# First steps of a two-layer Mamba kernel: input and conv weights ahead of the other weights, TensorE on a cleared tile meanwhile, constants built early, dt rows gathered by two queues

## What was changed

The loads are put in another order: taps and input weights of layer 0, then x of pair 0 (a semaphore for each image), then the packed weights, w_dt, layer 1's weights and x of pair 1. VectorE waits for the first two loads only, folds layer 0's taps, and builds the constants before it folds layer 1. GpSimd clears a tile, and TensorE runs four f32 matmuls (128x128 weights, 512 columns) on it before the first convolution; the wait for the packed weights moves to the first dbl matmul. Of the six DMAs that gather the rows of dt for the first item, three are issued from ScalarE's queue. The first u = delta*x is made by VectorE instead of GpSimd. In the decay the table is asked for before the wait for u, in all items.

```diff
@@ -77,6 +77,7 @@
 LEAD = {"ahead": 1, "ahead_c": C_LEAD, "ahead_a": 2, "ahead_a2": 1, "ahead_b": 3}
 SP_LEAD = dict(LEAD, ahead_b=B_LEAD)
 SUM_LAG = 4
+WARM = 4
 def fills_prep(kind, pair, at=None):
@@ -163,7 +164,7 @@
     load = lambda pair, slot: [(slot, "load", ROWS, pair, 0)]
     z_jobs = lambda fills, them: [x for x in fills if (x[1] in ("z", "gate")) == them]
-    now, later = load(0, -2) + load(1, -1) + [(CONSTANTS, "constants", ROWS, 0, 0)], []
+    now, later = [(CONSTANTS, "constants", ROWS, 0, 0)], []
     first = dict(PREP, xr=(0, 1, 2, 3, 4, 5), silu=(2, 3, 4, 5, 6, 7), dbl=(12, 13), z=LATER_Z)
     for s, name, kind, pair, i in fills_prep(ROWS, 0, first):
         if name in ("z", "gate"):
@@ -280,7 +281,7 @@
         s_sel, s_w, s_const, s_nega = sem("sel_made"), sem("weights_in"), sem("constants_ready"), sem("a_made")
-        s_taps, taps_in = sem("taps_folded"), sem("taps_in")
+        s_taps, taps_in, conv_in, s_warm = sem("taps_folded"), sem("taps_in"), sem("conv_weights_in"), sem("warm_tile_cleared")
         b_ready, b_used, b_made = sem("b_ready"), sem("b_used"), sem("b_made")
         b_spread = [sem(f"b_spread_{i}") for i in range(B_RING)]
         a_in_psum = sem("a_in_psum")
@@ -294,7 +295,7 @@
             "set_ready")}
         u_done = sem("u_done_rows")
         gated_done = {k: sem(f"gated_done_{k}") for k in (ROWS, BWD)}
-        x_loaded = [sem(f"x_loaded_{i}") for i in range(2)]
+        x_loaded = [[sem(f"x_loaded_{i}_{b}") for b in range(2)] for i in range(2)]
         out_stored, logged, rstd_done, norm_done = sem("out_stored"), sem("logged"), sem("rstd_done"), sem("norm_done")
         affine_done, s_split, s_sums = sem("affine_done"), sem("w_dt_split"), sem("w_sums")
@@ -381,25 +382,28 @@
         @block.sync
         def _(sp):
             taps = lambda layer: wpack[0:C, _cols["taps", layer][0]:_cols["taps", layer][0] + TAPS * DI]
+            xr = lambda layer: wpack[0:C, _cols["w_xr", layer][0]:_cols["w_xr", layer][0] + DI]
+
+            def load_x(pair):
+                for b in range(2):
+                    sp.dma_start(source(ROWS, pair)[:, b, :], x[2 * pair + b]).then_inc(x_loaded[pair % 2][b], 16)
+
+            sp.dma_start(w_conv[:, 0, :, :], taps(0).rearrange("p (m c) -> p m c", m=TAPS)).then_inc(conv_in, 16)
+            sp.dma_start(a_ring[0:C, 0, 0:DI], xr(0)).then_inc(conv_in, 16)
+            load_x(0)
             sp.dma_start(wp[:, :], wpack[:, 0:NKEPT]).then_inc(s_w, 16)
-            sp.dma_start(w_conv[:, 0, :, :], taps(0).rearrange("p (m c) -> p m c", m=TAPS)).then_inc(s_w, 16)
-            for layer in range(2):
-                at = _cols["w_xr", layer][0]
-                sp.dma_start(a_ring[0:C, 0, layer * DI:(layer + 1) * DI], wpack[0:C, at:at + DI]).then_inc(s_w, 16)
-            sp.dma_start(w_conv[:, 1, :, :], taps(1).rearrange("p (m c) -> p m c", m=TAPS)).then_inc(taps_in, 16)
             sp.dma_start(ring[0:DT_ROWS, 0:2, 0:3 * P],
                          wpack[0:DT_ROWS, _cols["w_dt", 0][0]:].rearrange("p (l c) -> p l c", l=2)).then_inc(s_w, 16)
+            sp.dma_start(w_conv[:, 1, :, :], taps(1).rearrange("p (m c) -> p m c", m=TAPS)).then_inc(taps_in, 16)
+            sp.dma_start(a_ring[0:C, 0, DI:2 * DI], xr(1)).then_inc(taps_in, 16)
+            load_x(1)
             def job(name, kind, pair, i, unit):
                 if name == "load":
-                    dst = source(kind, pair)
-                    if pair > 1:
-
-                        if pair > 2:
-                            landed(sp, "z", ROWS, pair - 1, 4, 5)
-                        wait(sp, out_stored, 64 * (pair - 2))
-                    for b in range(2):
-                        sp.dma_start(dst[:, b, :], x[2 * pair + b]).then_inc(x_loaded[pair % 2], 16)
+                    if pair > 2:
+                        landed(sp, "z", ROWS, pair - 1, 4, 5)
+                    wait(sp, out_stored, 64 * (pair - 2))
+                    load_x(pair)
                 elif name == "bc_in":
                     slot = parity(kind, pair)
                     sp.wait_ge(K["c_cut"][kind], 2 * (pair + 1))
@@ -413,6 +417,8 @@
                     landed(sp, "dbl", kind, pair, 0, 1)
                     both = lambda dst: dst.rearrange("p (j t) -> p j t", j=2)
                     for q, (g, _) in enumerate(DT_TERMS):
+                        if ordinal[kind, pair] == 0 and q >= len(DT_TERMS) // 2:
+                            continue
                         sp.dma_start(both(dt_in[2 * RANK * q:2 * RANK * (q + 1), :]),
                                      parts3[B_ROWS:SPLIT_ROWS, :, g, :]).then_inc(K["dt_loaded"][kind], 16)
                     for g in range(3):
@@ -458,7 +464,9 @@
         @block.tensor
         def _(pe):
-            pe.wait_ge(s_w, 80)
+            pe.wait_ge(s_warm, 1)
+            for _ in range(WARM):
+                nc.tensor.matmul(bank[:, 0, :], xs[:, 2, 0:P], xs[:, 2, 0:HALF], start=True, stop=True)
             def pick(k, n):
@@ -543,13 +551,12 @@
                 layer = LAYER[kind]
                 k, j = i // 2, i % 2
                 if name == "xr_first":
-                    if i == 0:
-                        if kind == ROWS:
-                            pe.wait_ge(x_loaded[pair % 2], 32 * (pair // 2 + 1))
-                        else:
-                            pe.wait_ge(affine_done, 2 * (pair + 1))
-                        if kind != BWD and pair == 0:
-                            pe.wait_ge(s_taps, layer + 1)
+                    if i == 0 and kind != BWD and pair == 0:
+                        pe.wait_ge(s_taps, layer + 1)
+                    if kind == ROWS and i in (0, 2):
+                        pe.wait_ge(x_loaded[pair % 2][k], 16 * (pair // 2 + 1))
+                    elif i == 0:
+                        pe.wait_ge(affine_done, 2 * (pair + 1))
                     room(unit)
                     convolve(unit, kind, pair, k, j, (0, 1))
                 elif name == "xr":
@@ -573,6 +580,8 @@
                                      start=True, stop=True).then_inc(produced[unit % 2], 1)
                     pe.wait_ge(s_const, 1)
                 elif name == "dbl":
+                    if ordinal[kind, pair] == 0 and i == 0:
+                        pe.wait_ge(s_w, 32)
                     landed(pe, "silu", kind, pair, i, 2 + i, 4 + i)
                     w = by_batch("w_dbl", layer)
                     product(unit, X_ROWS, [(w[k], half(xs[:, k, :], i)) for k in range(TILES)])
@@ -597,7 +606,7 @@
         @block.scalar
         def _(act):
-            act.wait_ge(s_w, 80)
+            act.wait_ge(s_w, 32)
             for layer in range(2):
                 nc.scalar.activation(neg_a[:, layer, :], col("a_log", layer), ACT.Exp).then_inc(s_nega, 1)
@@ -611,8 +620,8 @@
             def decay(g, dst, done):
                 kind, pair, k, n = step_at(g)
+                table("exp_and_others")
                 act.wait_ge(K["set_ready"][kind], 3 * pair + nth(k))
-                table("exp_and_others")
                 nc.scalar.activation(dst, delta_of(kind, pair, k), ACT.Exp,
                                      scale=neg_a[:, LAYER[kind], m_of(k) * NS + n:m_of(k) * NS + n + 1]).then_inc(done, 1)
@@ -651,6 +660,11 @@
                     src = full(u)
                     table("silu_and_others")
                     empty(u, nc.scalar.activation(half(xs[:, k, :], j), src, ACT.Silu, bias=sm[:, m_of(k), 4:5]))
+                elif name == "bc_in" and ordinal[kind, pair] == 0:
+                    landed(act, "dbl", kind, pair, 0, 1)
+                    for q, (g, _) in list(enumerate(DT_TERMS))[len(DT_TERMS) // 2:]:
+                        nc.scalar.dma_start(dt_in[2 * RANK * q:2 * RANK * (q + 1), :].rearrange("p (j t) -> p j t", j=2),
+                                            parts3[B_ROWS:SPLIT_ROWS, :, g, :]).then_inc(K["dt_loaded"][kind], 16)
                 elif name == "skip" and kind != BWD:
                     landed(act, "silu", kind, pair, 2 * i, 2 * i + 1)
                     nc.scalar.activation(yv_of(kind, pair, i), xs[:, i, :], ACT.Identity,
@@ -711,8 +725,7 @@
         @block.vector
         def _(dve):
-            dve.wait_ge(s_w, 80)
-            nc.vector.memset(eps[:, :], EPS)
+            dve.wait_ge(conv_in, 32)
             def fold(layer):
@@ -721,10 +734,9 @@
                 nc.vector.scalar_tensor_tensor(out=w_l, in0=w_l, scalar=1.0, in1=x_l, op0=ALU.mult, op1=ALU.mult).then_inc(s_taps, 1)
             fold(0)
-            dve.wait_ge(taps_in, 16)
-            fold(1)
             def constants():
+                nc.vector.memset(eps[:, :], EPS)
                 nc.vector.tensor_copy(sel[:, :, :], col("sel")[0:C, :].rearrange("p (b n) -> p b n", b=2)).then_inc(s_sel, 1)
                 dve.wait_ge(s_sel, 1)
                 for b in range(2):
@@ -758,6 +770,11 @@
                 dve.wait_ge(s_nega, 2)
```

(15 more changed lines are left out.)

## The computation

```python
def _mamba(u, W_in, conv_w, conv_b, W_x, W_dt, b_dt, A_log, D, W_out):
    xr, z = jnp.split(u @ W_in, 2, axis=-1)                       # 96 -> 192 + 192
    x = silu(causal_depthwise_conv(xr, conv_w, taps=4) + conv_b)
    dt, Bm, Cm = jnp.split(x @ W_x, [6, 6 + 16], axis=-1)
    delta = softplus(dt @ W_dt + b_dt)
    A = -jnp.exp(A_log)                                           # 192 x 16
    h = exp(delta * A) * h + (delta * x) * Bm                     # scan over time, 16 states
    y = sum_over_states(h * Cm) + x * D
    return (y * silu(z)) @ W_out

x = layernorm(_mamba(rows of x, layer 0))                         # 256 sequences of 32
out = _mamba(layernorm(x), layer 1) + flip(_mamba(flip(layernorm(x)), layer 1))   # 8 of 1024
```

## Baseline

| | |
|---|---|
| time, median of 3 (lowest to highest) | 2148.76 us (2145.57 to 2149.55) |
| time of the profiled execution / its span | 2145.41 us / 2143.4 us |
| busy: GpSimd, VectorE, TensorE, ScalarE | 91%, 87%, 84%, 54% |
| span up to the first scan | 60.0 us |
| 0 to 10 us: DMA | 232 GB/s, no matmul |
| 10 to 40 us: granted TensorE clock | 1.00 |
| 50 to 75 us: granted TensorE clock | 0.50 |
| VectorE product of 128x1024 f32 (L771) | 1.21 us, mean |
| table load of ScalarE (L609) | 1.28 us, mean |

### One profiled run, no edit

One profiled execution on the slowest core, in us unless ns is written; L12 is line 12 of the kernel. 1 busy time (PEld: TensorE's weight loads), 2 busy tenths in 40 slices (PEclk: granted clock), 3 DMA queues, 4 the chain that ended last, 5 costly groups with the idle time before them and its releaser, 6 DMA issues. The chain is left out here.

```text
span 2143.4 us, 16030 instructions
## 1 busy us (share of the span) xinstructions
PE 1796.1 (84%) x4426; PEld 693.7 (32%) x4426; DVE 1872.9 (87%) x1120; ACT 1163.1 (54%) x1206; POOL 1944.8 (91%) x852
## 2 busy tenths in 40 slices
PE   5797889887898889789889889879879878877777
PEld 2233233332333333233333333323333333223332
DVE  2888887887899988998899997998989998999994
ACT  2756465645746645644756745745575564453331
POOL 0998999888999999998999999899899999899996
PEclk9798999999999999999999989999999999988897
DMA  3567466536575767665665775685566576667673
GB/s 76 207 214 189 162 224 182 168 147 217 152 213 192 215 188 243 191 200 199 199 177 203 236 207 200 203 207 184 190 186 210 199 214 188 221 200 205 229 213 92
DMA packets 124454, 414.99 MB, mean 194 GB/s; under 512 B 18557, under 2 KB 22925, under 8 KB 124365
## 3 DMA queue, kind: packets, MB, share of 16 engines
q1 hardware_dynamic: 124364, 413.98, 63.4%
HBM read 403.48 MB, written 6.29 MB: 191 GB/s over the span
## 5 line engine op out<-in xcount | busy, mean ns | idle before, releaser
L856 POOL TENSOR_TENSOR ring<-ring,c_ring 128x1024 f32<-128x1024 f32 x576 | 1344.6, 2355 | 93.3 <-DVE ring L805 71.7
L487 PE MATMUL y_ps<-ring,wp 128*128 128x512 f32 x2304 | 1175.9, 628 | 48.0 <-DVE yv_fwd L785 25.6
L805 DVE TENSOR_TENSOR_SCAN ring<-a_ring,b_ps 128x1024 f32<-128x1024 f32 x392 | 895.4, 2284 | 32.3 <-ACT a_ring L616 2.3
L487 PEld LDWEIGHTS y_ps<-ring,wp 128*128 128x128 f32 x2304 | 451.0, 200 | 529.9 <-issue 415.3
L805 DVE TENSOR_TENSOR_SCAN ring<-b_ps,b_ring 128x1024 f32<-128x1024 f32 x184 | 417.2, 2273 | 59.3 <-POOL b_ring L850 31.3
L616 ACT ACTIVATE a_ring<-delta_ab,neg_a 128x1024 f32<-128x1024 f32 x240 | 271.8, 1140 | 183.8 <-DVE ring L805 183.2
L850 POOL TENSOR_TENSOR b_ring<-u_ab,b_ring 128x1024 f32<-128x1024 f32 x144 | 343.7, 2387 | 27.3 <-DMA b_ring<-b_rows 27.3
L771 DVE TENSOR_TENSOR b_ps<-u_ab,b_ps 128x1024 f32<-128x1024 f32 x240 | 290.9, 1212 | 79.3 <-PE b_ps L479 72.8
L616 ACT ACTIVATE b_ps<-delta_ab,neg_a 128x1024 f32<-128x1024 f32 x144 | 160.6, 1116 | 238.8 <-DVE ring L805 238.4
L609 ACT ACT_TABLE_LOAD x186 | 238.6, 1283 | 88.2 <-DVE ring L805 36.0
L616 ACT ACTIVATE a_ring<-delta_m,neg_a 128x1024 f32<-128x1024 f32 x152 | 173.6, 1143 | 154.1 <-DVE ring L805 153.8
(11 more groups left out here) (76 smaller groups left out, 967.8 us busy)
## 6 DMA issues: line engine op xcount, KB each, us to landing
c_ring<-c_rows SPq DMA_DIRECT2D x384, 512.0 KB, 4.9
c_ring<-c_rows SPq DMA_DIRECT2D x384, 256.0 KB, 4.3
b_ring<-b_rows SPq DMA_DIRECT2D x144, 512.0 KB, 5.2
b_ring<-b_rows SPq DMA_DIRECT2D x80, 256.0 KB, 5.2
out<-io SPq DMA_DIRECT2D x16, 192.0 KB, 5.2
io<-x SPq DMA_DIRECT2D x6, 384.0 KB, 7.1
b_in<-parts SPq DMA_DIRECT2D x36, 64.0 KB, 2.0
dt_in<-parts SPq DMA_DIRECT2D x72, 24.0 KB
```

Source lines behind the costliest of these rows:

```text
L487: nc.tensor.matmul(half(y_ps[:, :], j), ident, half(ring[:, g % RING, :], j), start=(n == 0), stop=(n == NS - 1)).then_inc(g_summed, 1)
L805: nc.vector.tensor_tensor_scan(out=h, data0=a, data1=b, initial=0.0, op0=ALU.mult, op1=ALU.add).then_inc(h_ready, 1)
L856: nc.gpsimd.tensor_tensor(r, r, c_ring[:, g % C_RING, :], ALU.mult).then_inc(g_ready, 1)
```

## Expected

The first item's preparation, a 60.0 us chain of waits, stands alone, and its gain shifts all that follows: 8.9 us up to the convolutions plus 5.0 from dt to scan, 13.9 off 2148.76; expected 2135.5 us, between 2130 and 2142.

## Timing with the edit

The edit hardly moved the run time (-0.36%).

| | before | changed |
|---|---|---|
| time, median (lowest to highest) | 2148.76 us (2145.57 to 2150.23) | 2138.00 us (2135.59 to 2140.11) |
| ratio to before, 95% interval | | 0.9964 (0.9946 to 0.9981) |
| profiled execution: time / span | 2145.41 / 2143.4 us | 2140.11 / 2138.3 us |
| first scan | 60.00 us | 47.17 us |
| mean granted TensorE clock | 0.94 | 0.933 |

The medians are 10.8 us apart; the ratio stands for 7.7 us, with an interval of 4.1 to 11.6 us.

What follows compares the result with a forecast made beforehand.

Steps and rivals of the forecast that it cites:

- Convolutions 5.6 us earlier: Start of the kernel: convolution matmuls, released by x at 13.36 us, would start near 7.8 us, a gain of 5.6 us.
- Eight slow records gone, 3.3 us: First convolutions: eight records at 0.86 us instead of 0.43 would be spent on the cleared tile, gaining 3.3 us.
- The packed weights near 11 us: Loads at the start: the packed weights would arrive near 11 us, in time for the first silu.
- dt 2.7 us earlier: dt matmul before the first scan: with two gather queues and constants long made, it would start about 2.7 us earlier.
- u and the table, 2.3 us together: Before the first scan: u on VectorE instead of GpSimd gains 1.1 us, the table load moved under u 1.2 us.
- The whole sum of the start: Up to the first scan: 8.9 us up to the convolutions plus 5.0 us from dt to the scan, 13.9 us.
- The sum is taken off the whole time: Behind the first scan: its gain should shift all that follows, so 13.9 us comes off 2148.76, about 2135.
- A microsecond back for the first C row: First item: the first C row, broadcast behind B's gathered rows, may cost a microsecond back.
- The strongest rival of the forecast: First steps wait for broadcast rows and GpSimd, clock of 0.50 lasts longer: 2147 us; chance within 0.2% is 0.07.

## Review

### Why the prediction was right, and where it was short

The kernel became faster because its first scan comes 12.8 us earlier (47.17 us instead of 60.00 in the profiled executions), and the steps behind it pass most of that shift on to the end. With the start of the changed kernel held back by 12.4 us again, by sixteen more matmuls on the cleared tile, the time rose from 2138.1 to 2149.1 us, 11.0 us (some 7 to 15 by the two intervals). With only the steps from dt to the first scan put back (dt gathered by one queue, u on GpSimd, the table load behind the wait) the first scan was 4.2 us later and the time 4.2 us longer.

The measured gain was smaller than the shift: the medians lay 10.8 us apart in the first measurement and 8.5 in a second, and the ratio was 0.9964 both times, 7.7 us. Two things are seen behind that, and neither is the whole account.

- In the profiled executions TensorE stood at 0.50 of its clock where the other engines wait for it, and most of the lead was lost there. But the mean granted clock was 0.940 and 0.933 in this pair, while over 24 executions of the kernel before and 9 of the changed one its medians were 0.937 and 0.938. So the low clock accounts for the loss between these two executions; that it makes the changed kernel as a whole gain less is not shown.
- The changed kernel held back to a first scan at 59.57 us took 0.15% longer than the kernel before (interval 0.04 to 0.27%), about 3 us, though the latter has its first scan at the same place (60.00 and 58.70 us in two profiles). These microseconds go with the changed program and not with the place of the first scan. Which part of the change makes them is open.

Point by point:

- Convolutions 5.6 us earlier, by loading x and the conv weights first: measured 5.5 us (13.36 to 7.88). Right, and the largest piece.
- Eight slow records gone, 3.3 us: the convolutions took 3.1 us less. The size was right, but its price was left out. The cleared tile holds the convolutions back: without it they began at 6.73 us, 1.15 us earlier, so that the tile is worth 2.1 us at the first scan and not 3.3. The time without it was 2138.3 us against 2138.1 with it, and the intervals are too wide to show 2 us. The order of the loads gave most of the gain ahead of the dbl matmuls: without the tile they began at 29.93 us, with it at 27.88, and before at 36.44.
- The packed weights near 11 us, in time for the first silu: ScalarE had them at 11.96 us, and the convolution matmuls were not held up (20.07 us from first to last). Right within a microsecond.
- dt 2.7 us earlier, by two queues and constants made early: measured 2.1 us. The row of before named the constants (neg_a) as the last releaser, and they were; but the gather landed at the same moment. With the constants early and one queue, the time from the first dbl matmul to the dt matmul was 15.19 us, as against 15.20 before and 13.13 with both. So the early constants gain nothing by themselves. By the rows of before the two queues would gain nothing alone either, as the constants ended at 51.56 us and the dt matmul began at 51.64; no run tested that. The size was missed because ScalarE's three issues took 3.04 us, more than half of the 5.10 us that SyncE needed for six, so halving the number did not halve the time.
- u and the table, 2.3 us together: 2.2 us.
- The whole sum of the start: 13.9 us forecast, 12.8 measured, of which the dt term explains 0.6.
- The sum is taken off the whole time. This step failed in part, and the forecast of 2135.5 us came within 2.5 us of the median although it made no allowance for a loss behind the first scan. Between the profiled executions the lead, by how much a scan starts earlier than before, fell from 12.8 us at step 12 to 4.6 us at step 57. The largest piece, 4.7 us at steps 56 and 57, is the first w_out: its four records took 3.97 us at a granted clock of 0.50 and 2.12 at 1.00 before, and VectorE waited 6.24 us instead of 3.04. Steps 13 to 17 lost 2.9 us, where the matmuls for z ran at 0.50. In a second profile of the changed kernel steps 13 to 17 lost nothing, since the clock stood at 1.00 there, while w_out met 0.50 again and lost 3.1 us. With four more matmuls in the wait ahead of w_out it ran at 1.00 and lost nothing, and that kernel took 2134.7 us; but its interval overlaps that of the changed kernel, and two other variants had the full clock at w_out without those matmuls.
- A microsecond back for the first C row: not seen. The first product with C, at 49.53 us, was released by the scan and not by the row.
- The strongest rival of the forecast had the first steps waiting for broadcast rows and GpSimd, and the low clock lasting longer. GpSimd waited 0.63 us for the first B row, and no lead was lost up to step 12: not the cause. The low clock around the first scan was over sooner and not later (at 1.00 from 62 us on, where it was 0.50 up to 75 us before). It did cost at later steps.

The same four z matmuls started at 79.06 and 78.88 us in the two profiles of the changed kernel, and took 3.75 us in one and 1.99 in the other. "TensorE: Matmul & The Clock Gate" of the Trainium skill, in Part 1 on the clock gate, says that the chip watches TensorE's activity on a time base that runs freely and is not reset when a kernel starts. The two profiles fit that; they do not test it.

What stays open besides the 3 us: whether the changed kernel meets the low clock at w_out more often than the kernel before. It did in both of its profiles; the four profiles of its variants and both of the kernel before had the full clock there. As for the part of the change that makes the 3 us, the early table load, u and the two queues are unlikely: with all three put back the kernel was still only 4.4 us faster than the kernel before (2142.3 against 2146.7 us), with its first scan 8.6 us earlier (51.37 against 60.00). The noise of one profile and of ten executions does not settle it.

### What to carry to other kernels

A chain of waits ahead of a steady stage is worth most of its microseconds: here a shift of 12.4 us moved the time by 11.0. But a change brings its own costs along, so hold the start back in the changed kernel and see whether the old time returns; here it came back 3 us too high. Sum the chain by what arrives last at each wait, and ask for each releaser what comes next behind it: where two inputs land at the same moment, making one of them early is worth nothing until the other is early too. Matmuls that warm TensorE cost what they run past the arrival of the data (1.15 us here), which comes off what they gain (3.2 us). And before a few microseconds in two thousand are explained by the code, take a second profile of the same kernel, and compare the profiled executions with the medians.

### What the runs showed of the hardware

- The same program has its stretches at the half clock at other places in each execution. Where TensorE was waited for, such stretches went with losses of 1 to 5 us. The executions of the changed kernel ranged from 2132.9 to 2143.7 us, those of the kernel before on the same chip from 2139.9 to 2150.1; of these 24, the eight with a mean clock of 0.935 or less took 2147.8 us in the mean, the seven with 0.938 or more 2144.9.
- The first loads varied too: x released the kernel before's convolutions at 13.36 and at 12.18 us with the same issues.
- Eight f32 records on the cleared tile took 6.73, 6.26 and 5.89 us in three executions. Their weight loads took 0.34 us each up to 7.45, 6.55 and 5.75 us, and 0.19 from there on, which fits a clock that rises at another record each time. The granted clock of the views cannot be read in these first microseconds: for 10 to 20 us of the kernel before it reads 1.00, though the weight loads took 0.34 us up to 19.2 us.
- An engine is held by issuing small gathers: 5.10 us for six on SyncE's queue, 2.64 us for three there and 3.04 us for three on ScalarE's.
